# A grouped convolution rewritten as a two-phase filter on even and odd tokens, with the first weight loads held and one quad reordered

## The edit

The host reorders the tokens of each pass: tile 0 holds the even tokens, tile 1 the odd ones (and the output is put back in order). A four-tap filter on even and odd phases is then formed from three products per output chunk instead of four: taps 0 and 2 on one phase, taps 1 and 3 on the other, and the sums of neighbouring taps on the sum of the phases; the outputs of the two tiles are combinations of the three. This takes 12 matmuls for 16. VectorE forms the sum of phases (`even_odd_sums`) and of taps (`tap_sums`), ScalarE copies one product to SBUF with a column of the past before it (`odd_out`), and VectorE combines (`conv_out`). The products lie in banks 4 to 7 instead of 0 to 2. `stats` moves from between panels 0 and 1 into the middle of panel 1.

Besides: the second and later weight loads of the first pass wait until the fourth of its nine loads of x has landed; ScalarE runs a one-column Ln on a constant ahead of the first real one; and in h2's first quad the products go P2, P5, P6 instead of P6, P5, P2, with VectorE's sums for that layer in another order.

```diff
# the convolution on TensorE
-        def conv(p, g, c):
...
-            for q in range(2 * KTAP):
-                icl, k = divmod(q, KTAP)
-                base = hring(2 * g + icl) + t * NT + 1 + k
-                ins = tensor.matmul(bk[n % 3][:, :], pan[:, ch, icl, k, :], el(base, NT),
-                                    start=(q == 0), stop=(q == 2 * KTAP - 1))
-            ins.then_inc(t_a, 1)
+        def conv(p, g, ch):
...
+                tensor.wait_ge(v_hsum, 16 * p + 2 * g + 2)
+                tensor.wait_ge(v_csum, 8 * p + g + 1)
...
+            def taps(out, weights, part, first, n):
+                for q in range(4):
+                    icl, j = divmod(q, 2)
+                    base = hring(2 * g + icl) + part * PART + first + j
+                    ins = tensor.matmul(out, weights(icl, j), el(base, n), start=(q == 0), stop=(q == 3))
+                return ins
+
+            def bank(r):
+                return bk[4 + (3 * oc + r) % 4][:, :]
+
+            if oc >= 2:
+                tensor.wait_ge(v_c2, 16 * p + oc - 1)
...
+            taps(bank(0), lambda icl, j: pan[:, ch, icl, 2 * j, :], 1, 1, NT).then_inc(t_cv, 1)
+            if oc >= 1:
+                tensor.wait_ge(a_odd, 16 * p + oc)
+            taps(bank(1), lambda icl, j: pan[:, ch, icl, 2 * j + 1, :], 0, 1, NT).then_inc(t_cv, 1)
+            if oc >= 1:
+                tensor.wait_ge(v_c0, 16 * p + oc)
+            taps(bank(2), lambda icl, j: both[:, ch, icl, j, :], 2, 1, NT).then_inc(t_cv, 1)
# panel: stats moves
+                if m == 1 and col == 2:
+                    stats(p)
...
-            panel(p, 0)
-            stats(p)
-            for m in range(1, NA):
+            for m in range(NA):
                 panel(p, m)
# ScalarE
+        def odd_out(p, oc):
...
+            scalar.activation(odd_row(oc)[:, 0:1], before[:, oc:oc + 1], AF.Copy, bias=0.0, scale=1.0)
+            scalar.activation(odd_row(oc)[:, 1:1 + NT], ps[:, :], AF.Copy, bias=0.0, scale=1.0).then_inc(a_odd, 1)
...
+        scalar.activation(statr[:, 8:9], consts[:, 2:3], AF.Ln, bias=EPS, scale=1.0)
         rstd(0, 0)
# VectorE
+        def even_odd_sums(p, g):
...
+                    vector.wait_ge(a_halo, 8 * p + g + 1)
+                vector.tensor_tensor(el(hring(ic) + 2 * PART + 1, NT + 1), el(hring(ic) + 1, NT + 1),
+                                     el(hring(ic) + PART + 1, NT + 1), ALU.add).then_inc(v_hsum, 1)
+
+        def tap_sums(p, g):
...
+            vector.tensor_tensor(csum(g).rearrange("p (q m) -> p q m", q=8), pan[:, :, 0, :], pan[:, :, 1, :],
+                                 ALU.add).then_inc(v_csum, 1)
+
-        def conv_out(p, g, c):
...
-            vector.scalar_tensor_tensor(hg(oc, t), bk[n % 3][:, :], params[:, P_CONVB + oc:P_CONVB + oc + 1],
-                                        sil(oc, t), ALU.add, ALU.mult).then_inc(v_conv, 1)
+        def conv_out(p, g, ch):
...
+            vector.tensor_tensor(row(3), even, prev, ALU.add)
+            vector.tensor_tensor(row(4), even, odd, ALU.add).then_inc(v_c0, 1)
+            vector.drain()
+            vector.scalar_tensor_tensor(hg(oc, 0), row(3), bias, sil(oc, 0), ALU.add, ALU.mult).then_inc(v_conv, 1)
+            vector.wait_ge(t_cv, 48 * p + 3 * oc + 3)
+            vector.tensor_tensor(row(5), bk[4 + (3 * oc + 2) % 4][:, :], row(4), ALU.subtract).then_inc(v_c2, 1)
+            vector.drain()
+            vector.scalar_tensor_tensor(hg(oc, 1), row(5), bias, sil(oc, 1), ALU.add, ALU.mult).then_inc(v_conv, 1)
...
-            for g in range(8):
-                for c in range(4):
-                    if g >= 1:
-                        sum_sq(p, g - 1, c)
-                    conv_out(p, g, c)
-                    sum_h(g, c)
+            for st in range(9):
+                if st < 8:
+                    even_odd_sums(p, st)
+                    tap_sums(p, st)
+                if st >= 1:
+                    g = st - 1
+                    for ch in range(2):
+                        conv_out(p, g, ch)
+                        for t in range(2):
+                            if g >= 1:
+                                sum_sq(p, g - 1, 2 * ch + t)
+                            sum_h(g, 2 * ch + t)
# the first loads, on GpSimd's queue
+                if p == 0 and i == 1:
+                    gpsimd.wait_ge(d_x[3], 16)
# h2's first quad on TensorE
             if j == 16:
-                tensor.wait_ge(a_c21, g)
-            product(p, j, "P2", WW, lambda k: act_in(layer, 1, k))
+                p2(p, j)
+                p5(p, j)
+                p6(p, j)
+            else:
+                p6(p, j)
+                p5(p, j)
+                p2(p, j)
# VectorE after h1's last quad
                     for b in range(2):
                         vector.wait_ge(d_rl[b], 16 * (2 * p + 1))
                         tsum1(1, b)
                     u3_c22(p, j)
+                    for b in range(2, 4):
+                        vector.wait_ge(d_rl[b], 16 * (2 * p + 1))
+                        tsum1(1, b)
                     for b in range(2):
                         tsum3(1, b)
-                    vector.drain()
-                    for b in range(2):
-                        tsum2(1, b)
...
+                    c21(p, j)
+                    for b in range(2, 4):
+                        tsum3(1, b)
+                    c12(p, j)
                     s2(p, j + 1)
-                    c21(p, j)
-                    c12(p, j)
...
+                    tsum2(1, 0)
```

More of the change, by code:

```diff
@@ L67 @@
 LN_PER_PANEL = (0,) + (3,) * 10 + (2,)
[L70 to L84, removed]
+QUAD_ORDER = ("P6", "P5", "P2", "P7", "P1 of the next", "P4", "P3")
+QUAD_ORDER_16 = ("P2", "P5", "P6", "P7", "P1 of the next", "P4", "P3")
 def prod(p, j, which):
@@ L90, in prod @@
         return base if j == 0 else base + 7 * (j - 1) + 5
-    step = {"P6": 1, "P5": 2, "P2": 3, "P7": 4, "P4": 6, "P3": 7}[which]
+    order = QUAD_ORDER_16 if j == 16 else QUAD_ORDER
+    step = order.index(which) + 1
     if j == 31 and step > 5:
@@ L146, in build_program @@
     xnh = es.enter_context(nc.sbuf_tensor("xnh", [128, HC * 4], BF16))
+    pprev = es.enter_context(nc.sbuf_tensor("pprev", [128, IC], F32))
+    plast = es.enter_context(nc.sbuf_tensor("plast", [128, IC], F32))
     hsave = es.enter_context(nc.sbuf_tensor("hsave", [128, IC * 4], BF16))
@@ L165, in xn, with csum, odd_row @@
         return el(B2 + k * T + t * NT, NT)
+    PART = 2 + NT
     def hring(ch):
-        return A1 + (ch % 4) * 1028
+        return A1 + (ch % 4) * 3 * PART
+    def csum(g):
+        return el(A2 + 4096 + (g % 2) * 1024, 1024)
+    def odd_row(oc):
+        return el32((A2 + 6144, A1 + 12 * PART)[oc % 2], PART)
     def sil(ch, t):
@@ L211, in row, with c11_row @@
         return af[:, r * 512:(r + 1) * 512]
+    def c11_row(j):
+        return row(5) if j == 16 else row(j % 2)
     def ln_mean(t):
@@ L253, in build_program @@
     v_stats, a_rstd, v_norm, t_xp, a_xn = sem("v_stats"), sem("a_rstd"), sem("v_norm"), sem("t_xp"), sem("a_xn")
+    t_cv, v_hsum, v_csum, a_odd, a_col = sem("t_cv"), sem("v_hsum"), sem("v_csum"), sem("a_odd"), sem("a_col")
+    v_c0, v_c2 = sem("v_c0"), sem("v_c2")
     t_a, t_halo, a_a, a_halo, v_conv = sem("t_a"), sem("t_halo"), sem("a_a"), sem("a_halo"), sem("v_conv")
@@ L313, in a1_done @@
                 if kind == 2:
-                    gpsimd.wait_ge(t_a, 96 * p + conv_tile(s, 3) + 1)
+                    gpsimd.wait_ge(t_cv, 48 * p + 6 * s + 6)
                 else:
-                    gpsimd.wait_ge(t_a, 96 * p + group_tile(s, 7) + 1)
+                    gpsimd.wait_ge(t_a, 64 * p + 8 * s + 8)
                     if kind == 0 and p == 0:
@@ L344, in _ @@
                 if i == 0:
-                    gpsimd.wait_ge(t_a, 96 * (p + 1))
+                    gpsimd.wait_ge(t_cv, 48 * (p + 1))
                 elif i == 4:
@@ L525, in tile_bank_free @@
         def tile_bank_free(p, n):
[L526 to L534, removed]
+            if n >= 3:
+                tensor.wait_ge(a_a, 64 * p + n - 3 + 1)
+            elif p > 0:
+                tensor.wait_ge(v_w3, 16 * (p - 1) + 8 + W3_BANK.index(n) + 1)
         def in_proj(p, s, i):
@@ L539, in in_proj @@
             li = 3 * s + kind // 2
-            n = group_tile(s, i)
+            n = 8 * s + i
             if t == 0 and ch == 0:
@@ L556, in halo @@
                 tensor.wait_ge(a_halo, s)
[L557 to L561, removed]
+            if s >= 2:
+                tensor.wait_ge(a_col, s - 1)
+            if s < 8:
+                pan = wslot(li % 8).rearrange("p (c k m) -> p c k m", c=2, k=HC)
+                for ch in range(2):
+                    for k in range(HC):
+                        ins = tensor.matmul(bk[3][:, ch * 4:ch * 4 + 4], pan[:, ch, k, :], xnh[:, k * 4:k * 4 + 4],
+                                            start=(k == 0), stop=(k == HC - 1))
@@ new lines, in halo @@
+            if s >= 1:
```

(200 more changed lines are left out.)

10 lines of the change are left out of this document (removed).

## The program it belongs to

```python
xn = layernorm(x)                                   # x: (2, 8192, 1024)
p = xn @ in_proj_w.T                                # 4096 outputs: h (2048) and gate (2048)
gate = silu(gate)
conv = conv1d(h, conv_w, taps=4, causal, groups=8)  # 256 channels a group
h = (conv + conv_b) * gate
hn = layernorm(h)
attn = (silu(hn @ fc_w.T) @ cproj_w.T + h) @ out_w.T
f = silu(xn @ w1.T * s1) * (xn @ w2.T * s2)         # 4096 wide
f = gelu(f @ h1.T * sh1)                            # 4096 x 4096
f = gelu(f @ h2.T * sh2)                            # 4096 x 4096
out = x + attn + f @ w3.T * s3
```

## The kernel as it stood

| | |
|---|---|
| time, median of 3 runs | 2960.86 us |
| time of the profiled execution | 2957.92 us |
| its span, slowest core | 2956.4 us |
| TensorE matmul (PE) busy | 2906.6 us, 98% |
| VectorE (DVE) busy | 1168.9 us, 40% |
| ScalarE (ACT) busy | 536.1 us, 18% |
| convolution matmuls (L576), x512 | 113.0 us busy, 0.0 us idle before |
| `in_proj` matmuls (L548), x1024 | 226.8 us busy, 2.2 us idle before |
| quads' matmuls (L679), x7168 | 1553.0 us busy, 8.2 us idle before |
| granted TensorE clock, share of full speed | 0.996 to 0.998 on all cores |

### Profiler output for the unedited kernel

How to read it: one execution, slowest core, us unless ns; L and a number is a source line. 1 busy time by engine, 2 the same in 40 slices (tenths; PEclk the granted TensorE clock), 3 DMA queues, 4 the chain that set the end, 5 groups by cost and what they waited for, 6 DMA issues and landing times.

```text
span 2956.4 us, 36590 instructions; the slowest of 8 cores (2949.9 to 2956.4 us)
## 1 busy us (share of the span) xinstructions
PE 2906.6 (98%) x13592; PEld 1317.2 (45%) x13592; DVE 1168.9 (40%) x1484; ACT 536.1 (18%) x837; POOL 266.5 (9%) x470
## 2 busy tenths in 40 slices
PE   6999999999999999999999999999999999999999
PEld 3444444444444444444444444444444444444444
DVE  3366232443333633333323662224434435344312
ACT  3325201111111111111123341011111111111100
POOL 1000100001111000001001011000000000000010
PEclk9999999999999999999999999999999999999999
DMA  7544844456777755557544457444555556555552
GB/s 149 85 79 72 130 112 90 67 87 113 115 115 119 126 93 95 93 94 216 132 104 83 75 86 122 127 73 68 91 91 91 91 97 110 91 91 91 91 185 86
DMA packets 108125, 305.07 MB, mean 103 GB/s; under 512 B 11440, under 2 KB 19248, under 8 KB 107696
## 3 DMA queue, kind: packets, MB, share of 16 engines
q0 software_dynamic: 75552, 243.36, 49.6%
q1 hardware_dynamic: 32400, 59.37, 6.4%
HBM read 504.60 MB, written 33.03 MB: 182 GB/s over the span
## 4 chain that ended last, share of the span: by engine, by line
PE 90%; DVE 3%; DVEq 3%; DMA 2%; issue 1%; ACT 1%; SPq 0%; ACTq 0%
PE bk L679 51%; PE bk L615 10%; PE bk L739 7%; PE bk L548 7%; PE bk L633 4%; PE bk L666 4%; PE bk L650 4%; PE bk L576 3%; DVE ab L1044 1%; DVEq L1043 1%; ACT stg L896 1%; DMA ab<-x 1%; DVEq L1006 1%; DVE ab L1046 1%; DMA ab<-c 0%
## 5 line engine op out<-in xcount | busy, mean ns | idle before, releaser
L679 PE MATMUL bk<-ab 128*128 128x512 bf16 x7168 | 1553.0, 380 | 8.2 <-DVE ab L1094 8.0
L679 PEld LDWEIGHTS bk<-ab 128*128 128x128 bf16 x7168 | 702.3, 98 | 858.2 <-issue 16.1
L615 PE MATMUL bk<-ab 128*128 128x512 bf16 x2048 | 447.5, 381 | 3.4 <-DVE ab L1053 2.0
L906 ACT ACTIVATE ab<-af,params_s 128x512 bf16<-128x512 f32 x196 | 141.5, 722 | 1070.2 <-DVE af L1128 599.8
L615 PEld LDWEIGHTS bk<-ab 128*128 128x128 bf16 x2048 | 200.3, 98 | 250.3 <-issue 13.1
L548 PE MATMUL bk<-ab 128*128 128x512 bf16 x1024 | 226.8, 382 | 2.2 <-ACT ab L833 1.3
L739 PE MATMUL bk<-ab 128*128 128x512 bf16 x1024 | 223.0, 379 | 1.5 <-ACT ab L833 1.2
L1053 DVE SCALAR_TENSOR_TENSOR ab<-bk,params_s,stg 128x512 bf16<-128x512 f32 x128 | 93.8, 749 | 219.4 <-PE bk L615 177.1
L896 ACT ACTIVATE stg<-bk,params_s 128x512 bf16<-128x512 f32 x128 | 85.0, 682 | 428.9 <-PE bk L615 428.8
L548 PEld LDWEIGHTS bk<-ab 128*128 128x128 bf16 x1024 | 100.6, 99 | 124.1 <-issue 5.9
L739 PEld LDWEIGHTS bk<-ab 128*128 128x128 bf16 x1024 | 99.9, 98 | 121.6 <-issue 3.0
(11 more groups left out here) (75 smaller groups left out, 1521.8 us busy)
## 6 DMA issues: line engine op xcount, KB each, us to landing
ab<-h1T POOLq DMA_DIRECT2D x128, 512.0 KB, 6.1
ab<-h2T POOLq DMA_DIRECT2D x128, 512.0 KB, 5.5
ab<-w12T POOLq DMA_DIRECT2D x64, 512.0 KB, 5.2
ab<-inprojT POOLq DMA_DIRECT2D x32, 512.0 KB, 11.0
ab<-w3b POOLq DMA_DIRECT2D x32, 512.0 KB, 10.8
ab<-x SPq DMA_DIRECT2D x17, 512.0 KB, 9.6
ab<-convP POOLq DMA_DIRECT2D x16, 512.0 KB, 9.7
af<-x SPq DMA_DIRECT2D x32, 256.0 KB, 3.4
```

The costliest lines, as they stand in the source:

```text
L615: ins = tensor.matmul(bk[bank][:, :], pan[:, w, k, :], xn(k, t), start=(k == 0), stop=(k == HC - 1))
L679: ins = tensor.matmul(bk[bank][:, :], wpan(s, 16)[:, k, :], src(k), start=(k == 0), stop=(k == 15))
L906: scalar.activation(dst, src, AF.Gelu, bias=0.0, scale=params[:, base + mm:base + mm + 1]).then_inc(inc, 1)
```

## Expected

TensorE, 98% busy, was taken to bound the kernel. Convolution about +7 us (20.8 saved, tails 24, banks 4), start 5 and quad 7 saved: sum -5 us, put a little lower for overlap at 2951 us, range 2930 to 2966.

## On the chip

Change in run time: +3.3%.

The changed kernel took 3056.8 and 3058.6 us, the kernel before 2958.8 to 2960.9 us on the same chip: a ratio of 1.033, 95% interval [1.0308, 1.0352]. The forecast was 2951 us, with a range of 2930 to 2966.

A forecast was written before the change was run, and what follows sets the result against it.

The forecast's parts named there:

- In a normal step, 14.7 us fit under 19 us of TensorE work: First stage of each pass: VectorE's longer work per step was claimed to fit beneath TensorE's, apart from late banks.
- the groups were to save 20.8 us: Convolution groups ahead of each pass's last two: fewer matmuls on TensorE were to save 20.8 us in all.
- less 4 for banks: Convolution, all groups together: 4 us allowed for banks that come free late.
- The tails: Last two convolutions of each pass: panel 1 waits for VectorE, TensorE 12 us later per pass at panel 2, costing 24.
- overlap may shorten: Tail chain at each pass's end: full durations were added up, so overlap might take off some microseconds a pass.
- VectorE's price: Convolution, per output chunk: three more VectorE adds, sums of 0.69 us each, 4.3 us becoming 6.3 us.
- The sums of phases and taps: VectorE's added phase and tap sums in the convolution: about 2 us per group, an estimate.
- The start: Wait for normed tokens: held loads and the early Ln should take some 5 us of 21.9, an estimate.
- h2's first quad: h2's first quad: the new order should take most of the 8.0 us wait, say 7.
- The rival in the prediction: Convolution: VectorE's longer chain holds a bank 2 us in each of 16 groups, 28 us on top, 2979 us.

## Review

### Why the prediction was wrong

**The main cause, missed altogether.** In the first stages of the two passes together TensorE waited 61 us for ScalarE's `in_proj` evictions, where it had waited 0.9 us before. ScalarE forms the squares of a group's outputs ahead of the next step's evictions. A square waits for VectorE's convolution output, and for VectorE's sum of the square that held its buffer a group earlier; and VectorE's work in a step had grown from 8.3 to 13.7 us. With the squares moved behind the fifth and seventh eviction of the next step, and no work taken from any engine, the kernel took 2977 us instead of 3057: 80 of the 98 us that the change had cost. The step of the prediction that failed is "In a normal step, 14.7 us fit under 19 us of TensorE work; I allow 4 us over all groups for banks that come free late". The work does fit, as the moved squares show (steps of 19.7 us with VectorE busy 13.7). What the sum left out is when it ends, and who stands behind it in another engine's order: three banks give TensorE 5.3 us of `in_proj` (in one step of pass 0 from 114.38 us on) before it needs the first one back, and the chain with the last square behind it ended at 125.2 us, 10.8 us after that start. So the twelve steps in which the groups were to save 20.8 us, less 4 for banks, cost 63 us (314.2 us in the two passes, 251.2 before).

About a fifth of what the moved squares gave back goes with the clock, behind the waits. In the changed kernel's step from 137.11 to 164.49 us the granted clock was 0.88, where it was 1.00 in a step with the squares moved; the first is 7.7 us longer, 5.8 us of it the wait for ScalarE, the rest (with 0.5 us of short gaps) matmuls at the lower of the two levels of the clock after the wait. The Trainium skill ("TensorE: Matmul & The Clock Gate", section "What's actually happening") describes a gate that throttles an array that has been idle; these rows agree.

**The tails: the mechanism was right, the size too small.** The prediction said that at the end of each stage, where two convolutions stand together, panel 1 would wait for VectorE and panel 2 come 12 us later per pass. It came 15.7 and 16.3 us later than before, counted from the start of those two convolutions (50.9 and 51.6 us, before 35.2), and the ten panels behind it lost 2.4 and 2.7 us more. In pass 0 panel 1 waited 12.5 us, and its first 16 matmuls then took 5.4 us (258.37 to 263.79) where 16 at the usual distance of 0.216 take 3.5: 2 us of the difference go with the clock, which was granted at 0.63 in that stretch. Panel 2 itself waited 0.8 us more for VectorE (until 269.96 us), for the statistics, whose matmuls (`stats`) now stand closer to it; the rest, about 1 us, was not traced. The prediction also lowered its time because "overlap may shorten" the chain; it didn't. With the last two groups of each pass convolved directly, besides the moved squares, this stretch to panel 2 fell by 12.4 and 11.7 us and the time from 2977 to 2954 us, though TensorE had 32 matmuls more. That is as far as the two repairs go: against the kernel before, the kernel with both has its twelve steps 18.9 us shorter (232.3 us), but takes 13.5 us more from the last two convolutions to the end of the panels, where TensorE still waits 22 us for VectorE's panel evictions.

**VectorE's price was right.** An add of 128x512 in fp32 took 691 to 692 ns, as forecast from the rows of before. The Trainium skill ("VectorE: DVE Perf Modes", section "The TRN2 errata — SBUF-src ops pay a fixed extra latency per instruction") gives a formula for such an add that comes to 691 ns (an estimate); this trace agrees. The sums of phases and taps, put at 2 us a group, took 1.5 (two of 0.424 and one of 0.683 us).

**The start: 5 us forecast, 0.7 measured.** The held loads and the early Ln left TensorE's wait for normed tokens at 21.2 us (21.9 before; over the eight cores 19.7 to 21.5, before 20.1 to 21.9), and the first convolution came at 61.9 us instead of 62.6. Why the held loads helped no more was not tried.

**h2's first quad: 7 us forecast, none measured.** The wait for the two passes was to fall from 8.0 us to about 1 and was 12.4. In the new order TensorE begins with P2, whose input waits for VectorE's sum `c21` (L1252) by way of ScalarE (L977), and ahead of that sum VectorE had waited, in order, for a piece of a reload from HBM (L1167). The timeline of the changed kernel:

```profile
1043.29 0.96 DVE L1167 TENSOR_TENSOR ab<-ab 128x1536 bf16<-128x1536 bf16 x1 [7.64 <-DMA ab<-c]
...
1046.61 0.69 DVE L1252 TENSOR_TENSOR af<-bk,af 128x512 f32<-128x512 f32 x1
...
1047.39 0.72 ACT L977 ACTIVATE ab<-af,params_s 128x512 bf16<-128x512 f32 x1 [12.74 <-DVE af L1252]
1048.26 27.12 PE L713 MATMUL bk<-ab 128*128 128x512 bf16 x117 [8.87 <-ACT ab L977]
```

With the held loads, the early Ln and the new order alone, and the convolution of before, the kernel took 2962.0 us (one execution) where the kernel before took 2957 to 2961: together they are worth nothing on the slowest core.

**The rival in the prediction** had the right sign: 2979 us if VectorE's longer chain held a bank 2 us in each group. It named VectorE's chain, but not the engine between, and was too small by 78 us. No run of the new filter shows the convolution's own banks held in a normal step: with the squares moved, its waits (6.9 us for VectorE and 5.6 for ScalarE) all lie in the last two groups of a pass.

### What to carry to other kernels

A stage fits when its latest result comes before the engine that needs it runs out of buffers; that the busy times fit is not enough. Before lengthening a chain on an engine that is half idle, follow who waits for its end, and what stands behind that wait in the waiting engine's order: here four squares, off the path by themselves, held the evictions that TensorE lived on. Where steps stand together without the work that usually covers the chain, as at the end of a stage, the cheaper form may cost more than the one it replaces, and the two can be mixed.

### What the runs showed that was not expected

The same program waits very differently on the eight cores. In h2's first quad of pass 0 of the changed kernel TensorE waited 0 us for ScalarE on cores 0, 3 and 7 and 8.9 to 11.1 us on cores 1, 2, 4 and 6; the first three took 3039.0 to 3040.6 us, the other four 3051.2 to 3057.1 (core 5 waited 4.7 us in pass 1 alone and took 3045.7). The trace shows VectorE held by the reload on the slow cores: there (1000 to 1060 us) it waited 11.8 to 14.0 us for it on those four, and 1.9 to 3.1 on cores 0, 3 and 7. On core 2, three of the four pieces landed a median of 7.4 us after their issue and the last, which is the smallest, 19.0 us. What delays that piece on some cores alone was not tried.

Each wait cost more than its own length: after a wait of 6.18 us for ScalarE, until 125.91 us in pass 0, TensorE's weight loads started at 126.29, 126.71 and 127.14 us, 0.43 us apart where 0.216 is usual, the lower of the clock's two levels (1.2 GHz). The granted clock was 1.00 in the 5.3 us of matmuls ahead of that wait and 0.56 in the 3.8 us behind it.
